# A product of four numbers per partition, as one VectorE operation or as four of one column

**Profile.** The page is one execution under the profiler, slowest core; times in us unless marked ns, Lnnn a source line. Parts: engine busy times, 40 slices in busy tenths (PEclk is TensorE's granted clock), DMA queues, the critical chain, the costliest instruction groups (busy, mean ns, idle before and its releaser), DMA issues. The chain is left out here.

```text
span 3749.5 us, 68818 instructions
## 1 busy us (share of the span) xinstructions
PE 2676.6 (71%) x10738; PEld 1709.8 (46%) x10739; DVE 3181.4 (85%) x13491; ACT 2271.4 (61%) x6394; POOL 2451.6 (65%) x1732
## 2 busy tenths in 40 slices
PE   2666766766888888886777777777777746667666
PEld 1224655655666666664333333333333324444444
DVE  8998688888899999996999999999999955555555
ACT  3994333333333333333888888888888847767676
POOL 0004877677887777775777777777777745555554
PEclk9997888888999999998888888888888878888888
DMA  9502466666555555554444444444444447676775
GB/s 369 224 0 59 89 126 148 150 143 135 107 105 103 102 103 103 103 105 100 151 164 171 157 157 172 164 157 166 170 157 158 154 162 230 215 224 217 222 224 185
DMA packets 308041, 576.38 MB, mean 154 GB/s; under 512 B 32095, under 2 KB 188034, under 8 KB 307982
## 3 DMA queue, kind: packets, MB, share of 16 engines
q1 hardware_dynamic: 212366, 419.40, 32.1%
q0 software_dynamic: 95616, 156.31, 21.7%
HBM read 316.70 MB, written 258.88 MB: 154 GB/s over the span
## 5 line engine op out<-in xcount | busy, mean ns | idle before, releaser
L1538 PE MATMUL banks<-w,hT 128*128 128x512 f32 x1568 | 822.2, 685 | 195.5 <-ACT hT L1318 190.8
L665 POOL DMA_INDIRECT agg<-msg,sidx x400 | 661.4, 1654 | 204.1 <-issue 110.8
L653 POOL DMA_INDIRECT rows_in<-in_x,gidx x400 | 426.7, 1067 | 435.9 <-DVE gidx L909 305.4
L1201 DVE SCALAR_TENSOR_TENSOR zone_c<-banks,rdeg,zone_c 128x256 f32 x784 | 379.4, 484 | 329.4 <-issue 131.1
L1566 PE MATMUL banks<-w,zone_c 128*128 x1568 | 480.6, 463 | 239.3 <-issue 135.8
L1538 PEld LDWEIGHTS banks<-w,hT 128*128 128x128 f32 x1568 | 335.6, 220 | 626.6 <-issue 517.4
L732 POOL DMA_INDIRECT w<-hs,gidx x392 | 371.3, 947 | 301.8 <-PE banks L1566 156.0
L1408 PE MATMUL banks<-pick,h 128*128 128x128 f32 x1600 | 289.3, 309 | 308.3 <-ACT h L1217 198.1
L1566 PEld LDWEIGHTS banks<-w,zone_c 128*128 128x128 f32 x1568 | 332.7, 228 | 387.5 <-issue 338.6
L1466 PE MATMUL banks<-w,hT 128*128 x1600 | 481.3, 429 | 17.3 <-issue 16.1
L1235 ACT COPY msg<-banks 128x256 f32<-128x256 f32 x400 | 148.0, 370 | 510.5 <-PE banks L1477 407.9
(11 more groups left out here) (233 smaller groups left out, 5726.5 us busy)
## 6 DMA issues: line engine op xcount, KB each, us to landing
out_rows<-zone_c SPq DMA_DIRECT2D x196, 512.0 KB, 2.7
agg<-bias SPq DMA_DIRECT2D x2, 25344.0 KB, 97.3
zone_c<-agg SPq DMA_DIRECT2D x98, 512.0 KB, 5.4
hs<-zone_c SPq DMA_DIRECT2D x98, 512.0 KB, 3.6
zone_c<-out_rows SPq DMA_DIRECT2D x98, 512.0 KB
rows_in<-in_x SPq DMA_DIRECT2D x97, 512.0 KB, 4.6
keyrow<-key_rows SPq DMA_DIRECT2D x100, 320.0 KB
zone_c<-bucket_rows SPq DMA_DIRECT2D x28, 448.0 KB
```

The source lines that it names most:

```text
L653: pool.indirect_dma_start(out=rows_in[p][:, j, :], out_offset=None, in_=x[:, :], in_offset=bass.IndirectOffsetOnAxis(ap=gidx[p][:, j:j + 1 ...
L665: pool.indirect_dma_start(out=agg[:, :], out_offset=bass.IndirectOffsetOnAxis(ap=sidx[p][:, j:j + 1], axis=0), in_=msg[p][:, j * D:(j + 1) ...
L1201: ins = v.scalar_tensor_tensor(to, bank[k % 8][:, 0:D], node, to, ALU.mult, ALU.add)
L1538: last = mm(bank[4 + j][:, :], hT[p][:, c, j * P:(j + 1) * P], w1[:, c, :], start=(c == 0), stop=(c == KC - 1))
```

**Timings so far.**

| what | before |
|---|---|
| median time of 3 runs | 3739.82 us (3735.89 to 3754.39) |
| profiled execution: its time, its span | 3751.24 us, 3749.5 us |
| busy over the whole span: VectorE | 3181.4 us (85%) |
| ScalarE | 2271.4 us (61%) |
| GpSimd | 2451.6 us (65%) |
| TensorE | 2676.6 us (71%) |
| product (line 1147), 98 times | 161 ns least, 1214 ns median, 1279 ns most |

**Task.**

```python
h = jnp.maximum(_layernorm(x, axis=-1), 0.0)
x = x + _L0_gnn_ref(h, edge_index, edge_type_8, L0_gnn_weight, L0_gnn_bias)
h = jnp.maximum(_layernorm(x, axis=-1), 0.0)       # (x - m) / sqrt(v + eps), node stage
x = x + _L1_gnn_ref(h, L1_gnn_W_self, L1_gnn_W_neigh, src, dst)
...
h_self = feat @ W_self
h_neigh = feat @ W_neigh
h_sparse = _maxk(h_neigh, MAXK)                    # MAXK = 32, node stage
```

**Patch.** The product of minus the mean and the reciprocal deviation, one operation on four columns of two tensors, becomes four operations, each on one column with a scalar per partition. The last of them signals what the one operation signalled.

```diff
                 dve.wait_ge(recip_n, b + 1)
-                v.tensor_tensor(shift[p][:, :], minus_mean[p][:, :], rstd[p][:, :], ALU.mult).then_inc(rstd_n, 1)
+                for j in range(B):
+                    last = v.tensor_scalar(shift[p][:, j:j + 1], minus_mean[p][:, j:j + 1], rstd[p][:, j:j + 1], None,
+                                           ALU.mult)
+                last.then_inc(rstd_n, 1)
```

**Effect.** Run time went down by 1.7%.

The kernel after takes 3675.89 us (median of 8 runs, 3670.88 to 3685.95), the one before 3739.71 us (median of 8 runs). The ratio is 0.9831, with a 95% interval of 0.9813 to 0.9849: 63.8 us less, or 0.65 us in each of the 98 batches of the node stage.

The account below looks back on a forecast made before the run. VectorE was taken to bound the node stage, until ScalarE at 85% takes over. A gain of 0.73 us per batch over 98 batches, 72 us, gave 3668 us, range 3648 to 3706.

Parts of the forecast that it names:

- The main cause: Node stage, VectorE's product of four numbers per partition: waits for a GpSimd instruction reading SBUF, 1.14 us to the next maximum.
- That the stage follows VectorE: Node stage: VectorE, busy 498.66 of 500 us, sets the pace; shortening its 12.9 us turn shortens the stage.
- Why the new form does not wait: New operations in the node stage: each has one one-column tensor and a scalar per partition, so no 1.2 us wait.
- the rival named in the prediction: New form also reads through GpSimd's port: first operation waits, three others add 0.25 us per batch, 3764 us; slower 0.10.
- The mis-sized term: Price of the four new VectorE operations per batch: 0.28 to 0.65 us, leaving a gain taken as 0.73 us.
- Its lower bound: Least price of the four operations, 0.28 us, from 0.07 us for a load of eight values ahead of a match.

**Why the prediction was right, and where it was off.**

The forecast was 3668 us, 3648 to 3706, faster with a chance of 0.85; measured were 3675.89 us.

**The main cause.** Before the change VectorE's product of four numbers per partition stood still until the first half of GpSimd's select product, begun 0.07 us earlier, was through: 1214 ns at the median, where the operation takes about 163 ns. That GpSimd is the cause was shown from both sides: with GpSimd's product replaced by a fill and VectorE's code untouched, the product took 163 ns and the kernel 70.8 us less; with the product moved in VectorE's order, ahead of the last half of the last match-and-replace, it took 554 ns and ended with another GpSimd instruction, the sum, and the kernel took 51.1 us less. In the kernel after, none of the 392 one-column operations waited (216 ns at most), and 0.64 us per batch went.

**That the stage follows VectorE** held. VectorE was busy 498.66 of 500 us before and 498.56 after, ScalarE went from 85% to 89% without taking over, and what VectorE gained, 62.7 us over 98 batches, is nearly the whole difference of 63.8 us.

**Why the new form does not wait** was only half understood. The prediction gave two properties, one tensor with a scalar per partition and a single column, and its price did not depend on which mattered. Both are needed, which no row of the kernel before showed; that the change had both was in part luck. One operation on four columns with a scalar per partition took 1221 ns and the kernel 3720.19 us, as the kernel before on that chip (3719.49). Four one-column operations with two tensors took 3845.51 us, 126 us more, as the first and the third each waited for one half of GpSimd's product (1.21 and 1.23 us). So the rival named in the prediction, that the scalar form waits for GpSimd as well, is what happens to this form on four columns; the change escapes it by the single column. The two waits seem not to be of one kind: in the one batch of each run in which the operation lay well inside a GpSimd fill, which only writes, the product of two tensors took its usual 0.16 us and the four-column scalar form was held to the fill's end, 0.35 us in place of 0.23.

The Trainium skill describes a scalar operation that uses both ports by streaming the two halves of its tensor at once, split on a dimension that is not of length one ("VectorE: DVE Perf Modes", section "Mode 2×_2P — use both read ports for one tensor"). One column leaves nothing to split; the wait with four columns (1221 ns) and its absence with one (216 ns at most) agree with that, though no run here shows the ports themselves. For two tensors from SBUF against a GpSimd instruction that reads SBUF, the Trainium skill ("SBUF — State Buffer", section "Who interferes with whom") names the conflict. The 1.21 and 1.23 us of the two waits agree.

**The mis-sized term** was the four operations: 0.41 us was taken for them (1.14 less a gain of 0.73), with bounds of 0.28 to 0.65 us, and 0.50 us was measured from the first to the next maximum. That makes 0.09 us per batch, 9 us in all, which covers the 8.2 us between the forecast gain of 72 us and the measured 63.8. Four operations of about 0.205 us each took 0.58 us together, so they began some 0.125 us apart; the forecast comes to 0.10. Its lower bound also rests on a misread row: the load of eight values took 0.08 us there and not 0.07, which makes 0.32 us for four. The stated range is wider than the bounds give (3656 to 3692 us), and the prediction gives no reason for that; the measured time lies in both.

**A floor that the prediction did not see.** Even a product that doesn't wait leaves 0.42 us until the next maximum begins: with GpSimd's product replaced by a fill it ran from 2510.84 to 2511.00, and the maximum began at 2511.26, with 0.26 us of idle time that the profile can't put down to a wait. With GpSimd's product left out for longer fills, a single operation of 0.16 us and one of 0.23 us both left 0.43 us (2506.26 to 2506.69, 2504.01 to 2504.44), so the floor is not the operation's own length; what makes it stays open. Before the change that gap lay hidden under the 1.2 us. So four short operations cost only 0.07 to 0.08 us per batch more than a single one that does not wait.

**What to carry to other kernels.**

Where a tiny VectorE operation takes as long as the GpSimd instruction beside it, compare its median with its fastest and with a sister elsewhere: the difference points to a wait. Here it could be taken out by changing the operand form, by moving the operation away from GpSimd's, or by changing GpSimd's. Test the form that is really meant: a scalar operand on four columns still waited here, four columns one by one with two tensors waited twice, and only a scalar operand on one column did not. Take as the gain the time up to VectorE's next useful instruction (here 0.64 us of a 1.2 us operation).

**What the hardware showed that was not expected.**

Two GpSimd instructions in a row cost two waits, not one. In the kernel with four one-column operations of two tensors, the second of them slipped in at 2511.30, between the halves of GpSimd's product; GpSimd's second half began at 2511.32, before VectorE's third operation at 2511.37, and that waited another 1.23 us. In the second batch of the stage, where nothing stopped them, the four took 0.37 us in all. Had the first wait bought VectorE a free stretch, three more operations would have cost about 0.2 us (an estimate from that 0.37 us, less the 0.16 us of one); they cost 1.29 us per batch more.

A GpSimd instruction that only writes is not harmless to every form either: the four-column scalar operation was held to the end of a fill, and the two-tensor product was not, each in one batch.
